# Eight experts' slots sorted by tiles of 128 instead of blocks of 256

### What does this kernel compute?

```python
x = x + _L0_gnn_ref(_layernorm(x), adj, ...)   # two graph convolutions
x = x + _L0_ffn_ref(_layernorm(x), ...)        # 6 experts, top 2
x = x + _L1_gnn_ref(_layernorm(x), adj, ...)   # 7 scaled copies of x, one product
x = x + _L1_ffn_ref(_layernorm(x), ...)        # 8 experts, top 2
...
# _L1_ffn_ref: E = 8 experts, D = 128, H = 512
logits = xt @ Wr + br
top_p, top_idx = jax.lax.top_k(jax.nn.softmax(logits), 2)
weights = top_p / top_p.sum(axis=-1, keepdims=True)
xe = xn[None] * ln_g[:, None, :] + ln_b[:, None, :]
h = gelu(einsum('end,edh->enh', xe, W1) + b1[:, None, :], approximate=False)
y = einsum('enh,ehd->end', h, W2) + b2[:, None, :]
out = (weights[:, :, None] * take_along_axis(transpose(y), top_idx)).sum(axis=1)
```

### Which lines change?

A part's slots are sorted so that each expert fills whole tiles of 128 rows. Two tiles in a row make a block, and each tile has an expert of its own: a part has at most 36 blocks, 72 in all. Each tile therefore has its own copy of W1, four products of 128 columns, four gelus of 128 columns, its own scale, address and bias instructions. Six buffers hold W1, one for a tile, and four, not six, the results in one of the pools of results. Two steps C stand before D, and the third layer of group 15 starts there and takes half steps (`between(k - 0.5)`, behind the step's `d_hidden` on TensorE). Groups 0 to 5, not 0 to 7, are finished within D, three steps apart. Helpers for row ranges and for the sums of ranks follow from that and are left out here.

```diff
-    NBD = [((g1 - g0) * N * 2 + ED * (BLK - 1)) // BLK for g0, g1 in PD]
+
+    NBD = [-(-(((g1 - g0) * N * 2 + ED * (P - 1)) // P) // BT) for g0, g1 in PD]
...
+    PLAN += [("C", 0, i) for i in range(2)]
...
-    OFF_LAST = dict(stats=0, nb=1, apply=1, t1=2, scaled=2, graph=3, resid=4, statsd=4, nbd=5, applyd=5,
-                    t2=6, logit=6, lg=7)
+
+    OFF_LAST = dict(stats=0, nb=1, apply=1, t1=1.5, scaled=1.5, graph=2, resid=2.5, statsd=2.5, nbd=3, applyd=3.5, t2=4, logit=4.5, lg=5)
...
-    FIRST[15] = AT[("D", 0, 1)]
+    FIRST[15] = AT[("C", 0, 0)]
...
+    EARLY = 6
+
+    FINAL = {AT[("D", 0, D0[1] + 18 + 3 * n)]: PD[0][0] + n for n in range(EARLY)}
+    LAST = list(range(EARLY, G))
...
-        LX, LZ, LW = 6, 6, 5
+        LX, LZ, LW, WB = 6, 4, 6, H
...
             def d_hidden(j):
+                at_d[j] = [pe.value_load(blkD_e[0:1, BT * j + t:BT * j + t + 1], min_val=0, max_val=ED - 1) for t in range(BT)]
                 pe.wait_ge(e_xT, j + 1)
-                pe.wait_ge(e_w1, j + 1)
-                for c in range(HC):
-                    if j >= 1 and c % 2 == 0:
-                        pe.wait_ge(e_h, HC * (j - 1) + c + 2)
-                    z = bank[1 + c // 2]
-                    ins = mm(z[:, (c % 2) * BLK:(c % 2 + 1) * BLK], W1s[:, j % LW, c * P:(c + 1) * P], xTD[:, j % 4, :],
-                             start=True, stop=True)
-                    if c % 2:
-                        ins.then_inc(e_hp, 1)
+                pe.wait_ge(e_w1, BT * (j + 1))
+                for t in range(BT):
+                    if j >= 1:
+                        pe.wait_ge(e_h, HC * (BT * (j - 1) + t + 1))
+                    for c in range(HC):
+                        ins = mm(bank[1 + t][:, c * P:(c + 1) * P], W1s[:, (BT * j + t) % LW, c * P:(c + 1) * P],
+                                 xTD[:, j % 4, t * P:(t + 1) * P], start=True, stop=True)
+                    ins.then_inc(e_hp, 1)
 
             def d_outer(j):
-                e = pe.value_load(blkD_e[0:1, j:j + 1], min_val=0, max_val=ED - 1)
-                pe.wait_ge(e_h, HC * (j + 1))
                 if j >= 2:
                     pe.wait_ge(e_y, j - 1)
                 for t in range(BT):
+                    pe.wait_ge(e_h, HC * (BT * j + t + 1))
                     for k in range(HC):
                         ins = mm(outer[j % 2][:, t * D:(t + 1) * D], hT[:, j % 2, k, t * P:(t + 1) * P],
-                                 W2b[:, bass.ds(e, 1), k * D:(k + 1) * D].rearrange("p a n -> p (a n)"),
+                                 W2b[:, bass.ds(at_d[j][t], 1), k * D:(k + 1) * D].rearrange("p a n -> p (a n)"),
                                  start=(k == 0), stop=(k == HC - 1))
                 ins.then_inc(e_yp, 1)
...
+                    between(k - 0.5)
...
             def gelus(j):
-                for c in range(HC):
-                    if c % 2 == 0:
-                        act.wait_ge(e_hp, 2 * j + c // 2 + 1)
-                    act.activation(hT[:, j % 2, c, :], bank[1 + c // 2][:, (c % 2) * BLK:(c % 2 + 1) * BLK],
-                                   ACT.Gelu, bias=W1s[:, j % LW, H + c:H + c + 1]).then_inc(e_h, 1)
+                for t in range(BT):
+                    act.wait_ge(e_hp, BT * j + t + 1)
+                    for c in range(HC):
+                        act.activation(hT[:, j % 2, c, t * P:(t + 1) * P], bank[1 + t][:, c * P:(c + 1) * P],
+                                       ACT.Gelu, bias=W1s[:, (BT * j + t) % LW, WB + c:WB + c + 1]).then_inc(e_h, 1)
...
-                places(ohD, ED, nt, slotD[:, :, g0 * NT:g1 * NT], D0[p])
-                for g in range(g0, g1, QB):
-                    step.add(dve.tensor_copy(fquarter(g)[:, :, D], tok2[:, g * NT:(g + QB) * NT]))
-                    step.add(dve.tensor_copy(fquarter(g)[:, :, D + 1], chosen[:, 0, (g - g0) * NT:(g - g0 + QB) * NT]))
+                places(ohD, ED, nt, slotD[:, :, g0 * NT:g1 * NT], BT * D0[p], P)
...
-                blocks(ED, NBD[p], blkD[:, D0[p]:D0[p + 1]], blkD_e[0:1, D0[p]:D0[p + 1]], P)
+                blocks(ED, BT * NBD[p], blkD[:, BT * D0[p]:BT * D0[p + 1]], blkD_e[0:1, BT * D0[p]:BT * D0[p + 1]], P)
...
             def d_weights(j):
-                at_d[j] = expert_d(j)
-                if j >= LW:
-                    dve.wait_ge(e_h, HC * (j - LW + 1))
-                dve.tensor_copy(W1s[:, j % LW, :], W1b[:, bass.ds(at_d[j], 1), :].rearrange("p a n -> p (a n)")).then_inc(e_w1, 1)
+                for t in range(BT):
+                    h = BT * j + t
+                    if h >= LW:
+                        dve.wait_ge(e_h, HC * (h - LW + 1))
+                    dve.tensor_copy(W1s[:, h % LW, :], W1b[:, bass.ds(at_d[j][t], 1), H - WB:].rearrange("p a n -> p (a n)")
+                                    ).then_inc(e_w1, 1)
 
             def d_inputs(j):
+                at_d[j] = [expert_d(BT * j + t) for t in range(BT)]
                 dve.wait_ge(e_tp, j + 1)
-                dve.tensor_scalar(xTD[:, j % 4, :], turned[j % 2][:, 0:BLK],
-                                  lngb_sb[:, bass.ds(at_d[j], 1), 0:1].rearrange("p a b -> p (a b)"),
-                                  lngb_sb[:, bass.ds(at_d[j], 1), 1:2].rearrange("p a b -> p (a b)"),
-                                  ALU.mult, ALU.add).then_inc(e_xT, 1)
-                dve.scalar_tensor_tensor(out=idx[:, j, :], in0=xbD[:, j % LX, :, D + 1], scalar=blkD[:, j:j + 1],
-                                         in1=xbD[:, j % LX, :, D], op0=ALU.not_equal, op1=ALU.add).then_inc(e_ix, 1)
+                for t in range(BT):
+                    ins = dve.tensor_scalar(xTD[:, j % 4, t * P:(t + 1) * P], turned[j % 2][:, t * P:(t + 1) * P],
+                                            lngb_sb[:, bass.ds(at_d[j][t], 1), 0:1].rearrange("p a b -> p (a b)"),
+                                            lngb_sb[:, bass.ds(at_d[j][t], 1), 1:2].rearrange("p a b -> p (a b)"),
+                                            ALU.mult, ALU.add)
+                ins.then_inc(e_xT, 1)
+                for t in range(BT):
+                    ins = dve.scalar_tensor_tensor(out=idx[:, j, t:t + 1], in0=xbD[:, j % LX, t, D + 1:D + 2],
+                                                   scalar=blkD[:, BT * j + t:BT * j + t + 1],
+                                                   in1=xbD[:, j % LX, t, D:D + 1], op0=ALU.not_equal, op1=ALU.add)
+                ins.then_inc(e_ix, 1)
 
             def d_result(j):
...
-                dve.tensor_tensor(results_d(j),
-                                  outer[j % 2][:, 0:BLK].rearrange("p (t d) -> p t d", t=BT),
-                                  W2b[:, bass.ds(at_d[j], 1), H:H + D].broadcast_to([P, BT, D]), ALU.add).then_inc(e_y, 1)
+                for t in range(BT):
+                    ins = dve.tensor_tensor(results_d(j)[:, t, :], outer[j % 2][:, t * D:(t + 1) * D],
+                                            W2b[:, bass.ds(at_d[j][t], 1), H:H + D].rearrange("p a n -> p (a n)"), ALU.add)
+                ins.then_inc(e_y, 1)
...
                         for n in range(3):
-                            d_weights(n)
                             d_inputs(n)
+                            if n < 2:
+                                d_weights(n)
                     if 0 <= i - 2:
                         d_result(i - 2)
                     if i == ND:
                         d_result(ND - 1)
+                    between(k - 0.5)
+                    if i + 2 < ND:
+                        d_weights(i + 2)
                     if i + 3 < ND:
-                        d_weights(i + 3)
                         d_inputs(i + 3)
```

More of the change, by code:

```diff
@@ L139, in program @@
     RANKS_D = {step_of("lg", PD[q][1] - 1) + 1: q for q in range(2)}
-    FINAL = {AT[("D", 0, D0[1] + 18 + 2 * n)]: g for n, g in enumerate(range(*PD[0]))}
-    LAST = list(range(*PD[1]))
+    EARLY = 6
+    FINAL = {AT[("D", 0, D0[1] + 18 + 3 * n)]: PD[0][0] + n for n in range(EARLY)}
+    LAST = list(range(EARLY, G))
     ctx = ExitStack()
@@ L278, in program @@
         cnti = sb("cnti", [P, 2, 8], I32)
-        NBM = max(max(NBB), max(NBD))
+        NBM = max(max(NBB), BT * max(NBD))
         iotab = sb("iotab", [P, NBM])
@@ L282, in program @@
         blkB = sb("blkB", [1, NBM])
-        blkD = sb("blkD", [P, D0[-1]])
+        blkD = sb("blkD", [P, BT * D0[-1]])
         blkB_e = sb("blkB_e", [1, B0[-1]], I32)
-        blkD_e = sb("blkD_e", [1, D0[-1]], I32)
+        blkD_e = sb("blkD_e", [1, BT * D0[-1]], I32)
         slotf = sb("slotf", [P, 2, MT])
@@ L359, in ftile, with frows, sums_of @@
             return FB[:, ((4 * k + g // QB) % 3) * QT + (g % QB) * NT + c, :]
-        def fquarter(g):
+        def frows(g, h):
+            a, b = (g % QB) * NT, (g % QB + h - g) * NT
             if g >= 3 * QB:
-                return FQ
+                return FQ[:, a:b, :]
             t = ((4 + g // QB) % 3) * QT
-            return FB[:, t:t + QT, :]
+            return FB[:, t + a:t + b, :]
```

(111 more changed lines are left out.)

### What does the profiler show before the change?

The page is one execution under the profiler, slowest core; times in us unless marked ns, Lnnn a source line. Parts: engine busy times, 40 slices in busy tenths (PEclk is TensorE's granted clock), DMA queues, the critical chain, the costliest instruction groups (busy, mean ns, idle before and its releaser), DMA issues.

```text
span 938.4 us, 16044 instructions
## 1 busy us (share of the span) xinstructions
PE 854.6 (91%) x4920; PEld 656.9 (70%) x4920; DVE 535.8 (57%) x1839; ACT 433.6 (46%) x990; POOL 440.6 (47%) x498
## 2 busy tenths in 40 slices
PE   8999999989898788999988999996999999999950
PEld 3555555545576676777766777886999999999950
DVE  4854491814635556888678767648444444467616
ACT  3306135162576555664643756442544444444424
POOL 3212047773000743630004777242777777777770
PEclk9999899999999899999999999998999999999995
DMA  8999001220234536100000111311333233356318
GB/s 252 252 213 295 9 1 51 64 71 29 62 92 135 145 87 236 46 24 1 1 1 29 51 54 52 86 49 32 87 95 86 89 90 87 118 187 178 109 54 268
DMA packets 112821, 90.77 MB, mean 97 GB/s; under 512 B 11274, under 2 KB 103440, under 8 KB 112484
## 3 DMA queue, kind: packets, MB, share of 16 engines
q1 hardware_dynamic: 99556, 62.58, 25.4%
q0 software_dynamic: 13184, 27.16, 8.8%
HBM read 41.18 MB, written 48.53 MB: 96 GB/s over the span
## 4 chain that ended last, share of the span: by engine, by line
PE 80%; DVE 11%; ACT 3%; issue 3%; POOL 1%; DMA 1%; DVEq 1%; POOLq 0%; SPq 0%; ACTq 0%
PE bank L1001 14%; PE bank L989 13%; PE bank L941 7%; PE bank L787 6%; PE bank L720 5%; PE bank L880 4%; PE bank L895 4%; PE bank L887 4%; PE bank L801 2%; PE bank L979 2%; PE bank L737 2%; PE bank L852 2%; PE bank L806 2%; PE bank L868 2%; PE bank L729 1%
## 5 line engine op out<-in xcount | busy, mean ns | idle before, releaser
L1285 ACT ACTIVATE mid<-bank,mid 128x256 f32<-128x256 f32 x312 | 130.5, 471 | 169.7 <-PE bank L989 168.0
L1001 PE MATMUL bank<-early,mid 128*128 x1248 | 153.8, 277 | 4.8 <-DVE FB L1737 4.8
L1001 PEld LDWEIGHTS bank<-early,mid 128*128 128x128 f32 x1248 | 147.3, 194 | 5.2 <-issue 5.0
L614 POOL DMA_INDIRECT xd_slots<-FB,slotD x96 | 94.6, 986 | 116.9 <-DVEq L1698 88.0
L989 PE MATMUL bank<-mid 128*128 128x256 f32 x624 | 148.4, 381 | 0.2 <-DVE mid L1715 0.2
L604 POOL DMA_INDIRECT ygx<-yb_slots,slotB x64 | 61.4, 960 | 130.3 <-DMA yb_slots<-early 79.4
L989 PEld LDWEIGHTS bank<-mid 128*128 128x128 f32 x624 | 113.1, 191 | 12.8 <-issue 0.4
L627 POOL DMA_INDIRECT zd_rows<-FB,idx x88 | 85.1, 967 | 44.0 <-issue 22.2
L589 POOL DMA_INDIRECT xb_slots<-FB,slotB x64 | 62.9, 983 | 20.2 <-issue 19.1
L1719 DVE TENSOR_SCALAR mid<-bank,lngb_sb 128x256 f32<-128x256 f32 x78 | 42.3, 543 | 51.6 <-PE bank L979 51.5
L1607 DVE SCALAR_TENSOR_TENSOR xs<-bank,cB,xs 128x128 f32<-128x128 f32 x192 | 53.7, 342 | 25.1 <-PE bank L895 24.0
(11 more groups left out here) (223 smaller groups left out, 1466.0 us busy)
## 6 DMA issues: line engine op xcount, KB each, us to landing
xd_slots<-FB SPq DMA_DIRECT2D x12, 845.0 KB, 14.5
mid<-xd_slots SPq DMA_DIRECT2D x78, 130.0 KB, 2.3
xb_slots<-zeros SPq DMA_DIRECT2D x2, 2688.0 KB, 18.8
early<-xb_slots SPq DMA_DIRECT2D x42, 128.0 KB, 2.4
yb_slots<-early SPq DMA_DIRECT2D x42, 128.0 KB, 1.8
out<-xs SPq DMA_DIRECT2D x16, 256.0 KB
early<-zd_rows SPq DMA_DIRECT2D x8, 512.0 KB, 5.7
early<-in_W2p SPq DMA_DIRECT2D x1, 2560.0 KB
```

The source lines that it names most:

```text
L614: pool.indirect_dma_start(XD[:, :], bass.IndirectOffsetOnAxis(ap=slotD[:, j, t:t + 1], axis=0), ftile(1, t // NT, t % NT), None).then_inc( ...
L1001: ins = mm(outer[j % 2][:, t * D:(t + 1) * D], hT[:, j % 2, k, t * P:(t + 1) * P], W2b[:, bass.ds(e, 1), k * D:(k + 1) * D].rearrange("p a ...
L1285: act.activation(hT[:, j % 2, c, :], bank[1 + c // 2][:, (c % 2) * BLK:(c % 2 + 1) * BLK], ACT.Gelu, bias=W1s[:, j % LW, H + c:H + c + 1]) ...
```

### How long did it take before?

| | |
|---|---|
| time, median of 3 runs (lowest to highest) | 943.61 us (939.34 to 944.6) |
| the profiled execution: its time, its span | 940.14 us, 938.4 us |
| TensorE matmul busy | 854.6 us, 91% of the span |
| TensorE weight load busy | 656.9 us, 70% |
| VectorE, GpSimd, ScalarE busy | 535.8, 440.6, 433.6 us |
| granted TensorE clock, mean | 0.969 |
| chain that ended last | TensorE 80%, VectorE 11%, ScalarE 3% |

### What did the forecast say?

TensorE was taken to pace D; -22.4 (six blocks) + 4.3 (W1 products) + 4 (start of D) - 6 (tail) = -20 us, or 923 us. Predicted 922 us, 8 times in 10 between 910 and 934.

### Faster or slower?

The edit saved 0.75% of the run time.

| | before | after |
|---|---|---|
| time, median of 11 runs | 944.49 us (939.34 to 946.86) | 934.96 us (933.28 to 941.19) |
| ratio, 95% interval | | 0.9925 (0.9901 to 0.9948) |
| profiled execution: time, span | 940.14, 938.4 us | 935.62, 933.5 us |
| TensorE's last product ends | 905.2 us | 900.4 us |
| GpSimd's last scatter ends | 913.8 us | 909.2 us |

The account below looks back on a forecast made before the run.

Parts of the forecast that it names:

- TensorE paces D at 3.74 us a block: Stretch D, about 653 to 905 us: TensorE runs block to block without a gap, 1.79 + 1.73 + 0.22 us.
- six blocks less are worth 22.4 us: Blocks of D: six go at 3.74 us each, 22.4 us saved.
- the W1 products by tile give 4.3 us back: W1 products in D: sixteen records of 128 columns take 1.79 instead of 1.73 us, 72 x 0.06 = 4.3 us lost.
- The gelus, though doubled, are covered: Gelus in D: eight half gelus at 0.42 us need 3.4 us a block, below TensorE's 3.8.
- The start of D costs 4 us more: Start of D: norm, turn and scaling of group 15's third layer stall TensorE about 4 us more than before.
- Routing part 1 starves TensorE as before: Routing of part 1: holds VectorE as long as before and starves TensorE by about as much.
- In the tail 6 us are won: After TensorE's end: GpSimd's queue starts 15 us earlier with 12 scatters fewer, ending 2 to 3 us behind, not 8.
- The price of 1.22 us a scatter: GpSimd's queue of scatters: each costs 0.97 + 0.25 = 1.22 us.
- the two groups moved behind D fit into a hole: Behind D: the two groups moved there fill a hole in which VectorE waits.

### Why was the prediction wrong?

The main cause: **the kernel ends a fixed time after GpSimd's last scatter, and GpSimd's queue behind the routing of part 1 was hardly shortened.** (A scatter is one indirect DMA of 128 rows to DRAM; the queue is the 64 scatters of part 1's rows to their slots and all scatters of results behind them, one per 1.264 us as a rule.) In seven executions of different kernels the span ended 24.2 to 24.7 us behind GpSimd's last scatter, and anything from 28.6 to 55.5 us behind TensorE's last product. Before the change the queue ran without a wait from 655.95 to 913.8 us, 202 scatters; after it, from 650.56 to 909.2 us, 200 scatters. The 4.6 us by which it ends earlier make up nearly all of the 4.9 us by which the span is shorter. Taking 57 us of W2 products from TensorE brought nothing (one run: 953.55 us; its scatters were slower, 1.35 us each); taking 20 scatters from GpSimd as well brought 923.55 us. TensorE was not far behind, though: the results were ready at least 5.1 us before their scatters, and with six blocks more GpSimd waited for them at the end.

Point by point:

- *TensorE paces D at 3.74 us a block, so six blocks less are worth 22.4 us, and the W1 products by tile give 4.3 us back.* The prices were right: a block took 3.79 us, and nothing paced it slower. Giving the changed kernel room for 78 blocks again cost 18.8 us of span, and in ratios 1.0163 against 0.9925, 2.4%. But the stretch in which TensorE is busy without a gap was read as the stretch that sets the end.
- *The gelus, though doubled, are covered.* Right in the steady stretch, where eight take 2.2 us of 3.8. Not so at the start of D, where the norms and copies of the third layer share ScalarE and VectorE with them: with the doubled gelus, W1 copies, scalings and bias adds undone for twelve blocks, 8 us came back (below).
- *The start of D costs 4 us more.* This term was mis-sized: it was about 14 us. TensorE ended 4.8 us earlier, and the blocks alone (-22.4 + 72 x 0.05) would have made it 18.8. At the start of D TensorE of the changed kernel idles for 5.1 us, because VectorE works on the statistics of two norms from 591.1 to 594.9 us and scales the first turned block only at 596.3, and for 3.0 us before the graph product of group 15, whose scaled copies VectorE makes from 603.7 to 606.2 us. It comes out of both waits at a granted clock of 0.50. Its timeline on TensorE:

```profile
597.17 0.66 PE L995 MATMUL bank<-ident,mid 128*128 128x128 f32 x2 [5.12 <-DVE mid L1749]
598.62 3.75 PE L1008 MATMUL bank<-mid 128*128 128x128 f32 x16 [0.79 <-DVE mid L1742]
...
606.31 0.76 PE L956 MATMUL bank<-gW_sb,fTc 128*128 128x128 f32 x2 [3.04 <-issue]
606.87 1.91 PE L956 MATMUL bank<-gW_sb,fs 128*128 128x128 f32 x8
...
610.39 1.06 PE L956 MATMUL bank<-gW_sb,fs 128*128 128x128 f32 x8
...
612.84 1.95 PE L1008 MATMUL bank<-mid 128*128 128x128 f32 x16
```

  The sixteen W1 records take 3.75 us instead of 1.95, the eight graph records 1.91 instead of 1.06. The loss is not that of the early third layer alone: with that layer at its old place and only the tiles changed, GpSimd's queue started at 671 us, 15 us later than before, and the kernel took 941.42 us, ratio 1.0009. Doing the first twelve blocks' gelus, W1 copies, scalings and bias adds for the whole block brought 8 of these 15 us back. The other 7 add up, by the timeline, from waits for the first inputs and gelus (1.5 us), from idle times of 0.39 us ahead of the W1 products and the half clock behind them (some 4 us), and from the routing (1 us); that part is read from the trace, not tested by itself.
- *Routing part 1 starves TensorE as before.* Right: TensorE waited 2.5 + 4.8 us before, 2.8 + 3.7 us after.
- *In the tail 6 us are won, since GpSimd's queue starts 15 us earlier and holds 12 scatters fewer.* This is the step that failed. The queue's start moved by 5.4 us, because the start of D took back what the earlier place gave. And the count was wrong: the six removed blocks are 12 scatters, but routing five steps earlier leaves ten more results unsent at that point (8 were sent before it, not 18). So 202 became 200. The forecast thus had the queue end some 30 us earlier, and it was 4.6: 9.6 us are missing at its start, 12.6 for the ten scatters, and 3.3 from a slower mean pace. (The price of 1.22 us a scatter was low too: the row behind it has 21.6 us of gaps for 71 scatters, 0.30 and not 0.25 us each.) GpSimd still ended 8.8 us behind TensorE, where 2 to 3 us were forecast and 8.6 had been. That the two groups moved behind D fit into a hole was right: VectorE does them between 900 and 906 us, and the tail behind GpSimd is 24.3 us long, as the 24.6 before.

The gain thus comes from the order of work: with the tiles alone GpSimd's queue started at 671 us, and the early third layer moves that to 651 and pays for it with ten scatters more in the queue, -20.3 + 12.6 us by the price of 1.264 us each; the last scatter came 6.2 us earlier, and the ratio went from 1.0009 to 0.9925. The tiles with their 72 blocks bring 15 us in the queue and lose it again at the start of D.

### What carries over to other kernels?

Where one engine looks saturated, ask which queue the end follows: take the last instruction of every engine in a few variants and see from which one the span keeps a fixed distance. Then look whether that engine waited for another one before it, and how long its inputs had been ready: that says how much can be gained there before the next engine sets the end. For an engine that drains a backlog, count what stands in its queue from the event that opens it to the end; moving that event earlier also moves work from in front of it into the queue. Halving the size of instructions on engines that are idle half of the time is cheap in a steady stretch and dear where a chain of short dependent steps shares their queues.

### What did the runs show of the hardware?

An indirect scatter of 128 rows held GpSimd for 0.96 us with a gap of 0.30 us, 1.264 us from start to start, as a rule. The Trainium skill, "DMA: Bandwidth & Descriptors", section "Latency and other measured facts", gives about 1 us to the first byte on this path and puts it down to the writing of descriptors. The 0.96 us of GpSimd's own work are near that, but the first byte came later here: the last scatter of the changed kernel started at 908.23 us, and its packets (the last 32 of GpSimd's DMA queue) moved from 909.77 us on, 1.54 us later.

It was not always constant: in both runs with half of the W2 products, in which TensorE drove the others faster, the 64 slot scatters took 1.09 us on average instead of 0.98, single ones up to 1.58 us, and the whole queue 1.35 to 1.36 us each instead of 1.29. From 680 to 700 us VectorE was busy for 14.6 us in the first of them, 12.1 us in the changed kernel. In that first run each of the 38 scatters of the queue that took over 1.2 us ran beside one of VectorE's W1 copies, 37 of them with a whole copy inside, but of the 135 that took under 0.98 us only 18 overlapped a copy by more than 0.05 us. The Trainium skill, "GPSIMD Engine Reference", section "Key points", says that GpSimd shares its interfaces to the on-chip memory (SBUF) with VectorE. That would fit, but it is not shown: in the changed kernel 39 of the 169 scatters under 0.98 us had a whole copy inside too, and no run here takes the copies away.

TensorE's granted clock fell to its lower level (1.2 of 2.4 GHz) behind short waits, too. In the kernel with the tiles alone it was 0.50 from 608 to 611 us, behind a wait of 2.06 us, and sixteen records took 2.96 us. In the changed kernel it was 0.50 from 597 to 602 us, behind 5.12 and 0.79 us, and they took 3.75 us, where 1.95 is the rule. The length of the last wait alone does not tell: in the kernel before the products behind a wait of 2.54 us ran at 1.00 (641 to 643 us), while in the kernel with the first twelve blocks by block the clock was 0.50 from 613.5 to 616 us, with waits of only 0.77 and 0.39 us just before. In the changed kernel TensorE idled 11.0 us from 590 to 630 us and lost some 4 us more in products at the lower clock (3.75 for 1.95, 0.89 for 0.60, 0.66 for 0.38 and 6.09 for 4.47 us).
